# Splitting the ffn experts' weights: pieces of 256 columns in each step, in place of 1024 columns in each fourth step

**Trace summary.** The page is one execution under the profiler, slowest core; times in us unless marked ns, Lnnn a source line. Parts: engine busy times, 40 slices in busy tenths (PEclk is TensorE's granted clock), DMA queues, the critical chain, the costliest instruction groups (busy, mean ns, idle before and its releaser), DMA issues.

```text
span 803.5 us, 19370 instructions
## 1 busy us (share of the span) xinstructions
PE 724.2 (90%) x6270; PEld 536.8 (67%) x6270; DVE 547.2 (68%) x1096; ACT 405.3 (50%) x853; POOL 339.5 (42%) x346
## 2 busy tenths in 40 slices
PE   3989889989999899886999999999999978888898
PEld 1446677777775565565777667777777767666786
DVE  2696677676664675754776955587666678888854
ACT  2852266656654566233455223533433466666674
POOL 0000255545541771045663222245556367777500
PEclk9999999999999999988999999999999999999999
DMA  6920046656651445026553223456655334444311
GB/s 216 326 94 1 26 139 205 183 165 211 183 123 61 136 142 210 1 73 219 157 158 105 68 62 82 120 160 161 170 156 131 95 93 127 133 125 121 91 49 47
DMA packets 74651, 102.92 MB, mean 128 GB/s; under 512 B 12128, under 2 KB 60576, under 8 KB 73920
## 3 DMA queue, kind: packets, MB, share of 16 engines
q1 hardware_dynamic: 59968, 64.46, 25.3%
q0 software_dynamic: 13296, 36.32, 17.1%
q10 hardware_dynamic: 1296, 0.91, 0.3%
HBM read 69.47 MB, written 27.98 MB: 121 GB/s over the span
## 4 chain that ended last, share of the span: by engine, by line
PE 62%; DVE 13%; ACT 12%; issue 10%; DMA 2%; POOL 1%; DVEq 0%; SPq 0%; ACTq 0%; POOLq 0%
PE bank L669 6%; PE bank L671 5%; PE bank L670 5%; PE bank L685 5%; PE bank L703 5%; PE bank L705 5%; PE bank L704 5%; ACT W1f L1089 4%; PE bank L580 2%; PE bank L581 2%; DVE work L1570 2%; PE bank L582 2%; PE bank L648 2%; PE bank L594 2%; ACT W1f L1082 2%
## 5 line engine op out<-in xcount | busy, mean ns | idle before, releaser
L435 POOL DMA_INDIRECT xg<-in_x,gather_cond x71 | 80.7, 1137 | 156.1 <-DVE gather_cond L1295 87.7
L435 POOL DMA_INDIRECT xg<-cond_out,gather_ffn x78 | 75.6, 969 | 166.6 <-PE bank L648 111.8
L970 ACT ACTIVATE hb_hi<-bank 128x512 f16<-128x512 f32 (+1 forms) x149 | 73.4, 493 | 81.0 <-PE bank L685 81.0
L1388 DVE TENSOR_TENSOR hs<-bank,xT_sb 128x512 f32<-128x512 f32 x78 | 53.8, 690 | 50.9 <-PE bank L671 45.5
L703 PE MATMUL bank<-W2f,hb_hi 128*128 x312 | 85.6, 274 | 0.2 <-DVE hb_lo L1397 0.2
L704 PE MATMUL bank<-W2f,hb_lo 128*128 x312 | 85.6, 274 | 0.0
L705 PE MATMUL bank<-W2f,hb_hi 128*128 x312 | 85.6, 274 | 0.0
L685 PE MATMUL bank<-cf,hs 128*128 128x128 f32 x454 | 75.0, 276 | 8.4 <-DVE hb_lo L1397 8.1
L446 POOL DMA_INDIRECT We<-cond_experts_out,slot_cond x64 | 63.5, 992 | 39.9 <-DMA cond_experts_out<-yo 19.5
L830 PE MATMUL bank<-hidden 128*128 128x256 f16 x256 | 58.9, 277 | 19.9 <-DVE hidden L1588 19.9
L685 PEld LDWEIGHTS bank<-cf,hs 128*128 128x128 f32 x454 | 57.1, 143 | 25.9 <-DVE hs L1388 8.1
(11 more groups left out here) (235 smaller groups left out, 1977.3 us busy)
## 6 DMA issues: line engine op xcount, KB each, us to landing
ffn_experts_out<-yo SPq DMA_DIRECT2D x78, 128.0 KB
cond_experts_out<-yo SPq DMA_DIRECT2D x71, 128.0 KB
spare<-in_wexp SPq DMA_DIRECT2D x16, 512.0 KB, 4.0
W1f<-in_xT SPq DMA_DIRECT2D x8, 512.0 KB, 6.7
W1f<-in_wexp SPq DMA_DIRECT2D x8, 512.0 KB, 6.5
cond_out<-We SPq DMA_DIRECT2D x32, 128.0 KB, 2.4
We<-norms SPq DMA_DIRECT2D x8, 512.0 KB
spare<-in_x SPq DMA_DIRECT2D x32, 128.0 KB, 2.6
```

What stands on the lines that cost most here:

```text
L435: pool.indirect_dma_start(out=to, out_offset=None, in_=src, in_offset=bass.IndirectOffsetOnAxis(ap=idx[:, t:t + 1], axis=0),).then_inc(x_i ...
L970: nc.scalar.activation(f2(hb_hi[:, T % 2, 0:n // P]), o[:, 0:n], how).then_inc(hhi_done, 1)
```

**Old kernel.**

| | before |
|---|---|
| time, median of 3 runs | 804.97 us (801.77 to 805.11) |
| profiled execution, its own time | 805.48 us |
| its span in the trace | 803.5 us |
| granted TensorE clock over the span | 0.977 of full speed |
| TensorE matmul busy | 724.2 us (90%) |
| VectorE busy | 547.2 us (68%) |
| ScalarE busy | 405.3 us (50%) |
| GpSimd busy | 339.5 us (42%) |
| chain that ended last, by engine | PE 62%, DVE 13%, ACT 12%, issue 10%, DMA 2% |

**Task.**

```
x += ffn(cond(x, cond_1024))

cond: shared = silu(x @ w1) * (x @ w3) @ w2
      h = gelu(x @ W1e[e])                 # 256 -> 256, top 2 of 8 experts
      y = h @ W2e[e]                       # 256 -> 256
      out = (shared + sum of gate * y) / 3
ffn:  h = relu(x @ W1[e] + b1[e])          # 256 -> 512, top 2 of 8 experts
      y = h @ W2[e] + b2[e]                # 512 -> 256
      out = sum of prob * y
```

**Modification.** Each weight block is split in four pieces of 256 columns, one piece in each of steps 1 to 64, on ScalarE and on VectorE. The early split of the cond experts' own weights keeps its form under new names. The counts that the load of the staging buffers, the ffn stage and the first W2 piece wait for are those of the pieces; the last of them is now the count that VectorE has reached when the gates, which lie in W2's room, are done.

```diff
--- before.py
+++ after.py
@@ -43,6 +43,8 @@
 AHEAD = 5
 XS = 5
 LS = 3
+PIECES = 4
+GATES_END = 24
 
 
 def turns(slot, n, ring=RING):
@@ -317,7 +319,7 @@
 
                 def load_weights(k):
                     if k >= LS:
-                        sp.wait_ge(w_lo, E + k - LS + 1)
+                        sp.wait_ge(w_lo, E + PIECES * (k - LS + 1))
                     sp.dma_start(late_stage[:, k % LS], wexp[:, k % E, 1024 * (1 + k // E):1024 * (2 + k // E)]
                                  ).then_inc(w_in[k % LS], 16)
 
@@ -662,7 +664,7 @@
                         if T >= CT + 2:
                             pe.wait_ge(act_done, T - 1)
                         if T == CT:
-                            pe.wait_ge(w_lo, 3 * E)
+                            pe.wait_ge(w_lo, E + 2 * E * PIECES)
                     for kc in range(KC):
                         wh = w[:, 0, bass.ds(e, 1), kc * n:(kc + 1) * n].rearrange("p o n -> p (o n)")
                         wl = w[:, 1, bass.ds(e, 1), kc * n:(kc + 1) * n].rearrange("p o n -> p (o n)")
@@ -878,19 +880,22 @@
                         act.wait_ge(log_posed, g - 1)
                     nc.scalar.activation(logT[:, g % 2, :], bank[4 + g % 2][0:E, :], ACT.Copy).then_inc(logT_copied, 1)
 
-                def weights_high(n):
-                    if n < E:
-                        act.wait_ge(we_in[n], 16)
-                        i = nc.scalar.activation(We[:, :, 0, n, :],
-                                                 early_stage[:, n].rearrange("p (m n) -> p m n", m=2), ACT.Copy)
-                    else:
-                        k = n - E
+                def early_high(n):
+                    act.wait_ge(we_in[n], 16)
+                    nc.scalar.activation(We[:, :, 0, n, :], early_stage[:, n].rearrange("p (m n) -> p m n", m=2),
+                                         ACT.Copy).then_inc(w_hi, 1)
+
+                def weights_high(i):
+
+                    k, cols = i // PIECES, slice(i % PIECES * 256, (i % PIECES + 1) * 256)
+                    if i % PIECES == 0:
                         act.wait_ge(w_in[k % LS], 16 * (k // LS + 1))
-                        if n in (E, 2 * E):
-                            act.wait_ge(w_lo, n)
-                        to = (W1f, W2f)[n // E - 1]
-                        i = nc.scalar.activation(to[:, 0, n % E, :], late_stage[:, k % LS], ACT.Copy)
-                    i.then_inc(w_hi, 1)
+                    if i == 0:
+                        act.wait_ge(w_lo, E)
+                    if k == E:
+                        act.wait_ge(w_lo, E + GATES_END)
+                    nc.scalar.activation((W1f, W2f)[k // E][:, 0, k % E, cols], late_stage[:, k % LS, cols],
+                                         ACT.Copy).then_inc(w_hi, 1)
 
                 x_high(0)
                 x_high(1)
@@ -932,7 +937,7 @@
                 for n in range(EARLY * SC):
                     shared_silu(n)
                     if n < E:
-                        weights_high(n)
+                        early_high(n)
                     shared_high(n)
                     if n in down_after:
                         g, u = down_after[n]
@@ -976,8 +981,8 @@
                         gelu(s - 1)
                     if 0 <= s - 2:
                         h_high(s - 2)
-                    if s % 4 == 1 and E + s // 4 < 3 * E:
-                        weights_high(E + s // 4)
+                    if 1 <= s <= 2 * E * PIECES:
+                        weights_high(s - 1)
                     if s == 28:
                         act.wait_ge(nrm_sum, 1)
                         nc.scalar.activation(nrm[:], nrm[:], ACT.Sqrt).then_inc(root_done, 1)
@@ -1272,15 +1277,17 @@
                 experts = expert_of_tiles(r, tile_expert[0][:])
                 order = (0, 1, 4, 5, 2, 3, 6, 7)
 
-                def weights_low(n):
+                def early_low(n):
                     dve.wait_ge(w_hi, n + 1)
-                    if n < E:
-                        i = TT(We[:, :, 1, n, :], early_stage[:, n].rearrange("p (m n) -> p m n", m=2),
-                               We[:, :, 0, n, :], ALU.subtract)
-                    else:
-                        to = (W1f, W2f)[n // E - 1]
-                        i = TT(to[:, 1, n % E, :], late_stage[:, (n - E) % LS], to[:, 0, n % E, :], ALU.subtract)
-                    i.then_inc(w_lo, 1)
+                    TT(We[:, :, 1, n, :], early_stage[:, n].rearrange("p (m n) -> p m n", m=2),
+                       We[:, :, 0, n, :], ALU.subtract).then_inc(w_lo, 1)
+
+                def weights_low(i):
+                    k, cols = i // PIECES, slice(i % PIECES * 256, (i % PIECES + 1) * 256)
+                    dve.wait_ge(w_hi, E + i + 1)
+                    to = (W1f, W2f)[k // E]
+                    TT(to[:, 1, k % E, cols], late_stage[:, k % LS, cols], to[:, 0, k % E, cols],
+                       ALU.subtract).then_inc(w_lo, 1)
 
                 def finish_cond():
                     dve.wait_ge(onehot_used, 8)
...
@@ -1417,9 +1424,9 @@
                         h_low(s - 2)
                     if 0 <= s - 3:
                         result(s - 3)
-                    if s % 4 == 1 and E + s // 4 < 3 * E:
-                        weights_low(E + s // 4)
-                    if s % 2 == 0 and 2 <= s < 24:
+                    if 1 <= s <= 2 * E * PIECES:
+                        weights_low(s - 1)
+                    if s % 2 == 0 and 2 <= s < GATES_END:
                         run(gates_cond, 1)
                     if s == 30:
                         dve.wait_ge(root_done, 1)
```

More of the change, by code:

```diff
@@ L1307, in _ @@
                     elif n == 2:
-                        weights_low(1)
+                        early_low(1)
                     elif n == 3:
@@ L1319, in _ @@
                     else:
-                        weights_low(6)
+                        early_low(6)
                     shared_low(n)
@@ L1324, in _ @@
                     elif n == 1:
-                        weights_low(0)
+                        early_low(0)
                     elif n == 2:
@@ L1332, in _ @@
                     elif n == 8:
-                        weights_low(2)
-                        weights_low(3)
+                        early_low(2)
+                        early_low(3)
                     elif n == 9:
-                        weights_low(4)
+                        early_low(4)
                     elif n == 10:
-                        weights_low(5)
+                        early_low(5)
                     else:
-                        weights_low(7)
+                        early_low(7)
                 def cond_gates():
```

**Outcome.** The kernel now needs 1.1% less time.

The changed kernel takes 796.27 us (median of 5 runs, 794.75 to 797.48) against 805.11 us before (5 runs, 801.77 to 805.59): a ratio of 0.9891, 95% interval 0.9868 to 0.9914. Its profiled execution took 794.75 us, with a span of 792.7 us, its fastest; that of before took 805.48 us, near its slowest.

What follows compares the result with a forecast made beforehand. TensorE was taken to set the pace where the change acts; 0.42 us saved for each of 16 blocks gave 6.7 us, so 804.97 - 6.7 = 798.3 us, between 795.0 and 803.0 us.

Steps and rivals of the forecast that it cites:

- TensorE paces a step without a split: Cond stage: without a weight split, first products follow each other by 1.90 us, TensorE's own pace.
- a step's slack: Cond steps: a piece delays x's low part some 0.3 us, and it is still ready before its product.
- both bursts: 1024 columns keep ScalarE 1.06 us, then VectorE 1.23 us; one step's slack does not hold both late parts of x.
- A piece was put at 0.3 to 0.4 us: 256 columns added per step on ScalarE and VectorE; VectorE then busy 1.6 to 1.7 us of 1.90.
- the 0.3 us forecast: The piece, standing after the result's copy on VectorE, delays x's low part by some 0.3 us.
- 0.42 us for each of 16 blocks: Cond stage: saving per weight block, between 0.39 us from step times and 0.46 us from waits; 6.7 us in all.
- TensorE's own 1.90 us: Cond stage after the change: all steps should run at this pace, four taking 7.60 us against 7.99.

Runs made afterwards that it cites:

- the second trace: The changed kernel measured once more, unaltered, against the kernel before on the same chips: 796.48 us, ratio 0.9908.

**Why the prediction was right, and where its sum was off.**

The forecast was 798.3 us, 6.7 us less than before; measured were 796.27 and 796.48 us, 8.8 and 8.3 us less by the medians. The main cause is the one forecast: a block of 1024 columns on ScalarE and then on VectorE made the low part of x late for TensorE's next product, and pieces spread over the steps do not. With a block, x's low part started 1.74 us behind the copy ahead of it, with a piece 0.66 us; TensorE's waits for it fell from 5.5 to 1.5 us between 130 and 240 us. Before the change a step whose product comes behind a block took 2.29 us and the other steps 1.96; after it all took 1.95 in the mean. The cond stage, from its first to its last low part of x, fell from 143.96 us to 136.55 and 137.64 us.

That it is the lateness is shown from both sides. The same small pieces put together in each fourth step, on both engines, gave 801.83 us with 5.0 us of such waits and 2.20 us for a step behind them. The old whole blocks, with only VectorE's subtraction moved behind x's low part, gave 799.34 us with 1.7 us of such waits, and four steps behind the square root took 7.83 us against 8.15 before and 7.80 in the changed kernel. That run had 5.4 of the 8.3 us by the medians; why it had not the rest is open.

Point by point:

- That TensorE paces a step without a split was right, and so was that a step's slack takes up a short delay. 512 columns in each second step, a delay of 0.93 us, kept about the whole gain (797.11 us, ratio 0.9917).
- That both bursts together exceed the slack was right, and neither does so alone. The product's waits for x's low part were 5.5 us with both blocks whole, 1.7 us with ScalarE's alone (798.36 us) and 1.0 us with VectorE's alone (799.77 us). Put by the delay of x's low part behind the copy, runs of up to 1.46 us have 1.0 to 1.7 us of waits, those of 1.67 and 1.74 us have 5.0 and 5.5. VectorE's block alone still left the kernel some 3 us slower than the changed one, with no such wait to show for it; that cause is open.
- A piece was put at 0.3 to 0.4 us. Its record is 0.42 us, just above, but the next instruction starts 0.33 us behind its start, and x's low part starts only 0.19 us later than in a step without a piece (0.66 us behind the copy against 0.47), less than the 0.3 us forecast. As the records overlap so, VectorE sat idle for 0.68 us of a step in the changed kernel's trace, and not for the 0.2 to 0.3 us that a sum of records left it. The Trainium skill, VectorE: DVE Perf Modes, section on the TRN2 errata, has (N+151)/0.96 ns for a float32 addition of two tensors; for 256 columns that is an estimate of 424 ns, for 1024 of 1224 ns. The trace agrees within 9 ns, with 415 and 1226 ns.
- The step that failed in size is the term of the sum, "0.42 us for each of 16 blocks", from steps that "all run at TensorE's own 1.90 us". The 1.90 us came of one pair of steps; before's own steps without a block take 1.96 us in the mean (21 steps behind the square root), so that a block costs 0.33 us there. In the changed kernel the steps came out at 1.94 to 1.97 us (7.74 and 7.80 us for four; 7.88 in the second trace), and against 8.10 and 8.15 us before a block gives back 0.22 to 0.36 us, 3.5 to 5.8 us for 16.
- The sum had no other term, and the stage's 7.4 us in the first pair of traces holds some. 3.9 us lie in 44 steady steps with eleven blocks, 1.1 us in the first nine steps, 0.9 us in eleven others, and 1.4 us in six steps around a square root that ScalarE takes in the middle of the stage (15.80 to 14.37). These last are nearly all the clock: before's trace has a granted clock of 0.91 over 20 us there against 1.00 in all the other traces, and with the four pieces put together the six steps took 14.54 us without it. Without this 1.3 us the stage gained about 6.1 us, and 5.0 us in the second trace. The term was too large and the other parts were missing; that the two nearly make up for each other is luck.
- The clock was left out of the sum, and that the measured gain passed the forecast is in good part its doing. By runs of one mean clock the change is worth 7.4 us at 0.981 (803.8 us in the mean of 21 runs before, 796.4 of 6 runs after) and 6.3 us at 0.985 (801.3 of 3 runs, 795.0 of 2), near the 6.7 us forecast. At 0.981 the kernel with VectorE's block moved takes 800.0 us (4 runs) and that with 512 columns 796.2 us (4 runs). The 8.8 us of the first comparison, and the 4.1 us that its pair of traces shows in the stage behind, come with more time at the high level. Both traces of the changed kernel have that shorter stage (105.4 and 105.8 us), those of all other kernels 107.1 to 109.5; the kernel with 512 columns had 109.1 us in its slowest execution (800.66 us) and other executions down to 794.02 us. Whether the change makes the clock's falls rarer, or two traces happened to be alike, is left open.

**What to carry to other kernels.**

Where an engine works through its queue in order beside a stage that another engine paces, side work should be cut or placed by how late it makes the next instruction that the pacing engine waits for, against the slack of that one. The engine's total load tells little: VectorE's was 547.2 us before and 547.7 after. Look at the place before the size: the long instruction put behind the urgent one, where the engine would idle, brought 5.4 of the 8.3 us here with no instruction made shorter. Take a steady step from many steps of the trace and not from a pair. Also compare runs at the same granted clock before a rest of 1 or 2 us is explained.

**What the runs showed of the hardware.**

Back to back, ScalarE's 256-column copies start about 0.30 us apart (1.33 us for four, a record 0.42) and VectorE's 0.34 us, so cutting 1024 columns into four cost VectorE 1.43 us against 1.23 and not 1.66.

VectorE's subtraction of a whole block lengthens GpSimd's gather that starts within it. GpSimd's timeline before, where a block ran from 187.53 to 188.76 us:

```profile
185.85 0.94 POOL L435 DMA_INDIRECT xg<-in_x,gather_cond  x1 [0.94 <-PE bank L641]
187.76 1.81 POOL L435 DMA_INDIRECT xg<-in_x,gather_cond  x1 [0.96 <-PE bank L641]
189.88 0.95 POOL L435 DMA_INDIRECT xg<-in_x,gather_cond  x1 [0.30 <-issue]
```

The gather took 1.81 us in place of 0.94. All 14 gathers that started 0.23 to 0.25 us into a block took 1.80 to 1.82 us and ended 0.82 us behind it. The same 0.82 us came out where they started 0.23 us into a piece of 256 columns (in the kernel with ScalarE's block whole; they took 1.01 to 1.02 us) and 0.50 us into a block (in that with VectorE's block whole; 1.53 us). With the block moved, here from 187.17 to 188.39 us, a gather that had started 0.38 us ahead of it was not lengthened, nor was the block, and so it went with all 14 that started 0.37 to 0.39 us ahead of one:

```profile
186.79 0.95 POOL L435 DMA_INDIRECT xg<-in_x,gather_cond  x1 [0.97 <-PE bank L641]
188.70 0.95 POOL L435 DMA_INDIRECT xg<-in_x,gather_cond  x1 [0.96 <-PE bank L641]
```

The Trainium skill, SBUF — State Buffer, section "SBUF: two separate sides", tells of a pair of ports that VectorE, in an instruction with two inputs in SBUF as the block's subtraction is, shares with GpSimd instructions that read SBUF; whichever starts first has it for the whole instruction, and the other is blocked. The first of the two traces agrees, with the gather's 1.81 us; in the second the block ran beside a gather that had started first and took 1.22 us all the same, and for this pair of instructions the measurement decides.

The longer gathers are not what the change gained. Between 130 and 240 us GpSimd still waited 44.1 us for TensorE before the change, and with the four pieces put together the gathers were short (972 ns) and most of the gain was gone.
